# Two cross-attention layers and an MLP: folded values of three batches made during attention, MLP set-up and first loads reordered

## Chip, cores and metric

The kernel runs on one core of a Trainium2 chip. The metric is the device time of one execution in microseconds (us); less is better.

## The reference

Two cross-attention blocks over one context, each with an appended bias key and value, and then an MLP with exact GELU. Everything is float32. There are 4 batches of 512 rows of 512, a context of 64 rows per batch, 16 heads of 128, and 2048 hidden units.

```python
def _cross_attention(q_in, kv_in, wq, bq, wk, bk, wv, bv, wo, bo, bias_k, bias_v):
    qh = (q_in @ wq + bq).reshape(b, q_len, H, K)
    kh = (kv_in @ wk + bk).reshape(b, t, H, K)
    vh = (kv_in @ wv + bv).reshape(b, t, H, K)
    kh = jnp.concatenate([kh, jnp.broadcast_to(bias_k, (b, 1, H, K))], axis=1)
    vh = jnp.concatenate([vh, jnp.broadcast_to(bias_v, (b, 1, H, K))], axis=1)
    logits = jnp.einsum('bqhk,bthk->bhqt', qh, kh) / scale
    weights = jax.nn.softmax(logits, axis=-1)
    ctx = jnp.einsum('bhqt,bthk->bqhk', weights, vh).reshape(b, q_len, H * K)
    return ctx @ wo + bo

for each of two layers:
    h = _layer_norm(x, ln_scale, ln_offset)
    x = x + _cross_attention(h, ctx_2048, ...)
h = _layer_norm(x, ln_mlp_scale, ln_mlp_offset)
x = x + jax.nn.gelu(h @ w_fc1 + b_fc1, approximate=False) @ w_fc2 + b_fc2
```

## The kernel before

The 2048 rows are 16 tiles of 128, four tiles to a batch. In each layer TensorE first makes the keys, a matrix M from wq and the keys (so that logits are one product of the normalised rows), the values, and then the folded values, which are values times wo. There are 32 products of folded values per layer (8 pairs of heads, 4 batches), and each is split into two halves of float16: ScalarE writes the high half and VectorE writes the low half out of the PSUM bank. All 32 are made after the logits of tiles 0 and 1, through six banks, and then the loop over tiles runs the logits of tile i and the attention of tile i-2. In the MLP, fc1 of hidden block n+1 stands ahead of fc2 of block n on TensorE; between them ScalarE applies GELU, GpSimd makes the high half and VectorE the low half. Each engine runs its own instructions in program order, so the order of the calls below fixes what waits for what.

Of the kernel before, what the change touches and what calls it, by code (L numbers as in the profile page):

```python
# [36 lines left out]
VW_BANKS = 6  # L37
# [13 lines left out]
def program(nc, x_d, ctx_d, w_d, vec_d, rows_d, w12_d, y_d):  # L51
    with ExitStack() as ctx:
# [96 lines left out]
        vw_bank = [kvp[0][:], kvp[1][:], acc[0][:], acc[1][:], pairs[0][:, 0:BLK], pairs[0][:, BLK:2 * BLK]]  # L149

        s_vec = sem("s_vec")
        s_ctx = sem("s_ctx")
        s_orow = sem("s_orow")
# [39 lines left out]
        s_vlo = sem("s_vlo")  # L193
        s_bn = sem("s_bn")
# [68 lines left out]

        def late_blocks(f):
            return range(2 * (f + MLP_AHEAD), min(2 * (f + MLP_AHEAD + 1), 2 * FC))

        @block.sync
        def _(sp):
# [54 lines left out]
            sp.dma_start(vec[:], vec_d).then_inc(s_vec, 16)  # L323
            sp.dma_start(cT, ctx_d.rearrange("p (c s) -> p c s", c=C)).then_inc(s_ctx, 16)
            load_wk(0, 0)
# [93 lines left out]
        def _(pool):  # L419
# [110 lines left out]
            for b in range(B):  # L530
                for f in range(FC):
                    n = FC * b + f
                    m = TPB * (b + 1) + f // 3
                    more = b + 1 < B and f < 12
                    if more and f % 3 == 0:
                        rstd_mlp(m)
                    if more and f % 3 == 2:
                        lo_mlp(m)
                    pool.wait_ge(s_gelu, n + 1)
                    if n >= 2:  # L540
                        pool.wait_ge(s_fc2, n - 1)
                    g.tensor_scalar(gh[:, f % 2, 0], g32[:, f % 2], up[:, UP_G:UP_G + 1], 1.0,  # L542
                                    ALU.mult, ALU.mult).then_inc(s_ghi, 1)
                    if more and f % 3 == 1:
                        affine_mlp(m)
                    if b == 0 and 8 <= f < 12:
                        add_crow_mlp(f - 8)
                    if b + 1 < B and f >= 12:
                        add_crow_mlp(TPB * (b + 1) + f - 12)

        @block.scalar
        def _(act):
# [53 lines left out]
            def vw_hi(l, j):  # L606
                for b in range(B):
                    k = B * (J * l + j) + b
                    act.wait_ge(s_vwmm, k + 1 if b == 0 else B * (J * l + j + 1))
                    a.activation(v16[:, b, j, 0], vw_bank[(B * j + b) % VW_BANKS], ACT.Copy,  # L610
                                 scale=up[:, UP_VW:UP_VW + 1]).then_inc(s_vhi, 1)
# [15 lines left out]

            for l in range(LAYERS):
# [18 lines left out]
                vw_hi(l, 0)  # L647
                vw_hi(l, 1)
                probs_hi(base)
                vw_hi(l, 2)  # L650
                exps(base + 1)
                vw_hi(l, 3)
                rows_hi(base + 3)
                for j in range(4, J):
                    vw_hi(l, j)
                act.wait_ge(s_crowmm, l + 1)
                a.activation(crow[:], acc[0][:], ACT.Copy).then_inc(s_crow, 1)
                for i in range(2, T):
                    probs_hi(base + i - 1)
                    exps(base + i)  # L660
                    if i + 2 < T:
                        rows_hi(base + i + 2)
                    if l == LAYERS - 1:
                        if i >= 8 and i % 2 == 0:
                            hi_mlp((i - 8) // 2)
                        if i == 15:
                            for k in range(MLP_AHEAD):
                                w_hi(k)
                probs_hi(base + T - 1)

            for k in range(MLP_AHEAD, 2 * MLP_AHEAD):
                w_hi(k)
            for b in range(B):
                for f in range(FC):
                    n = FC * b + f
                    if b + 1 < B and f < 12 and f % 3 == 2:
                        hi_mlp(TPB * (b + 1) + f // 3)
                    act.wait_ge(s_fc1, n + 1)
                    if n >= 2:
                        act.wait_ge(s_g, n - 1)  # L680
                    o = V_BFC1 + f
                    a.activation(g32[:, f % 2], kvp[f % 2][:], ACT.Gelu, scale=dn_f[:, 0:1],  # L682
                                 bias=vec[:, o:o + 1]).then_inc(s_gelu, 1)
                    if b == 0:
                        for k in late_blocks(f):
                            w_hi(k)

        @block.vector
        def _(dve):
# [102 lines left out]
            def vw_lo(l, j):  # L792
                for b in range(B):
                    k = B * (J * l + j) + b
                    dve.wait_ge(s_vhi, k + 1)
                    v.scalar_tensor_tensor(v16[:, b, j, 1], vw_bank[(B * j + b) % VW_BANKS], up[:, UP_VW:UP_VW + 1],  # L796
                                           v16[:, b, j, 0], ALU.mult, ALU.subtract).then_inc(s_vlo, 1)
# [34 lines left out]
            def tile_out(n):  # L832
                dve.wait_ge(s_pv, n + 1)
                dve.wait_ge(s_xc, n + 1)
                v.scalar_tensor_tensor(x[:, n % T, :], acc[n % 2][:], dn_vw[:, 0:1], x[:, n % T, :],
# [23 lines left out]
            for l in range(LAYERS):  # L859
# [54 lines left out]
                vw_lo(l, 0)  # L914
                tile_sums(base)
                vw_lo(l, 1)
                tile_top(base + 1)
                vw_lo(l, 2)
# [3 lines left out]
                vw_lo(l, 3)  # L922
                tile_sums(base + 1)
                for j in range(4, J):
                    vw_lo(l, j)
                for i in range(2, T):
# [3 lines left out]
                    probs_lo(base + i - 1)  # L930
                    if i + 2 < T:
# [14 lines left out]
                    tile_sums(base + i)  # L946
                    if i == 3:
# [17 lines left out]
            for k in range(MLP_AHEAD, 2 * MLP_AHEAD):  # L965
                w_lo(k)
            tile_out(ATT - 1)

            for b in range(B):
                for f in range(FC):  # L970
                    n = FC * b + f
                    m = TPB * (b + 1) + f // 3
                    more = b + 1 < B and f < 12
                    if more and f % 3 == 0:
                        stats_mlp(m)
                    dve.wait_ge(s_ghi, n + 1)
                    v.scalar_tensor_tensor(gh[:, f % 2, 1], g32[:, f % 2], up[:, UP_G:UP_G + 1], gh[:, f % 2, 0],  # L977
                                           ALU.mult, ALU.subtract).then_inc(s_g, 1)
                    if b == 0:
                        for k in late_blocks(f):  # L980
                            w_lo(k)
                    if more and f % 3 == 0:
                        norm_mlp(m)
# [9 lines left out]

        @block.tensor
        def _(pe):
            t_ = nc.tensor

            def kv_pair(l, phase, j):
                u = pair_no(l, phase, j)
                pe.wait_ge((s_wv if phase else s_wk)[j], 16 * (l + 1))  # L1000
                if u >= 2:
                    pe.wait_ge(s_kv, u - 1)
                for hh in range(2):
                    h = 2 * j + hh
                    w = wqv_at(h) if phase else wk_at(h)
                    for c in range(C):
                        last = t_.matmul(kvp[j % 2][:, hh * BS:(hh + 1) * BS], w[:, c * P:(c + 1) * P], cT[:, c, :],  # L1007
# [22 lines left out]

            def vw_pair(l, j):
                pe.wait_ge(s_wo[j], 16 * (l + 1))
                pe.wait_ge(s_kv, pair_no(l, 1, j) + 1)
                for b in range(B):
                    k = B * j + b
                    if k >= VW_BANKS:
                        pe.wait_ge(s_vlo, B * J * l + k - VW_BANKS + 1)
                    elif k < 2:
                        pe.wait_ge(s_kv, pair_no(l, 1, J))
                    elif k < 4:  # L1040
                        pe.wait_ge(s_qkb, H * (l + 1))
                    else:
                        pe.wait_ge(s_ls, 2 * (T * l + 1))
                    for par in range(2):
                        last = t_.matmul(vw_bank[k % VW_BANKS][par * S:(par + 1) * S, :],  # L1045
                                         v_at(2 * j + par)[:, b * S:(b + 1) * S], wo_at(2 * j + par),
                                         start=True, stop=True)
                    last.then_inc(s_vwmm, 1)

            def logits(n):  # L1050
# [6 lines left out]
                elif i == 2:  # L1057
                    pe.wait_ge(s_vlo, B * J * l + 30)
# [10 lines left out]
            def attend(n):  # L1069
# [4 lines left out]
                if i == 0:  # L1074
                    pe.wait_ge(s_vlo, B * J * (l + 1))
                    pe.wait_ge(s_crow, l + 1)
                if n >= 2:
                    pe.wait_ge(s_xr, n - 1)
                for half, vhalves in ((0, (0, 1)), (1, (0,))):
                    if half:  # L1080
                        pe.wait_ge(s_ptlo, 16 * (n + 1))
                    for j in range(J):
                        for vhalf in vhalves:
                            last = t_.matmul(acc[slot][:], pt_lo[:, j, :] if half else pt_hi[:, slot, j, :],  # L1084
# [37 lines left out]
            for l in range(LAYERS):  # L1122
                base = T * l
                pe.wait_ge(s_ctx, 16 * (l + 1))
# [69 lines left out]
```

## Time and profile before

| | |
|---|---|
| time, median of 3 runs | 938.87 us (938.5 to 941.97) |
| the profiled execution: its own time, its span | 938.3 us, 936.5 us |
| TensorE (PE) busy | 907.2 us, 97% of the span |
| VectorE (DVE) busy | 589.9 us, 63% |
| ScalarE (ACT) busy | 386.4 us, 41% |
| GpSimd (POOL) busy | 370.5 us, 40% |
| chain that ended last, by engine | PE 89%, DVE 6%, DMA 1% |

The busy times are sums over the span. The waits of an engine are the stretches in which it was idle, put down to the instruction or transfer that ended them. The chain of waits follows the work that ended last back to the start.

### The profile page before, as it was taken

What the parts mean: (1) busy time and instruction counts of PE and PEld (TensorE: products, weight loads), DVE (VectorE), ACT (ScalarE), POOL (GpSimd) and SP (SyncE); (2) the same over time, 40 slices, a digit from 0 to 9 for tenths busy, and PEclk for the clock granted to TensorE, in tenths of its full rate; (3) what the DMA queues carried; (4) which work ended last, traced back from release to release, by engine and by line L of the source; (5) the groups of instructions that cost most, each with busy time, mean ns of one, the idle gap of its engine ahead of it and who ended that gap; (6) DMA issues with size and microseconds to landing.
All of it is one profiled execution on the core that took longest, in us unless ns stands there. A gap on an engine that the chain in (4) does not pass through costs nothing.

```text
span 936.5 us, 12061 instructions
## 1 busy us (share of the span) xinstructions
PE 907.2 (97%) x4164; PEld 477.6 (51%) x4164; DVE 589.9 (63%) x987; ACT 386.4 (41%) x1012; POOL 370.5 (40%) x399
## 2 busy tenths in 40 slices
PE   7999989999999999989999999899999999999998
PEld 6888524444445888723444444344444444444443
DVE  5988697877766798877778886657532242233112
ACT  1473485555553176275555665344212111111111
POOL 0094124554431058113556664336535335341111
PEclk9999999999999999999999999999999999999999
DMA  9954332346876535211345577510010110101001
GB/s 326 346 174 147 99 93 46 71 78 128 191 171 184 203 119 174 68 35 23 72 77 106 113 160 176 199 22 12 12 57 12 23 45 15 21 12 46 1 1 45
DMA packets 147074, 91.33 MB, mean 98 GB/s; under 512 B 120387, under 2 KB 120515, under 8 KB 145989
## 3 DMA queue, kind: packets, MB, share of 16 engines
q1 hardware_dynamic: 147012, 90.56, 36.4%
q8 instruction: 33, 0.54, 0.2%
q14 instruction: 29, 0.23, 0.1%
HBM read 56.99 MB, written 4.19 MB: 65 GB/s over the span
## 4 chain that ended last, share of the span: by engine, by line
PE 89%; DVE 6%; DMA 1%; issue 1%; ACT 1%; POOL 1%; SPq 0%; DVEq 0%; POOLq 0%
PE pair L1114 17%; PE pair L1064 17%; PE kvp L1099 17%; PE acc L1084 16%; PE kvp L1007 12%; PE pair L1027 5%; DVE vreg L796 2%; PE acc L1019 1%; PE kvp L1045 1%; PE pair L1045 1%; PE acc L1045 1%; DVE tot L817 1%; DVE x L991 1%; DVE mreg L749 1%; DMA mreg<-weights_dram 1%
## 5 line engine op out<-in xcount | busy, mean ns | idle before, releaser
L977 DVE SCALAR_TENSOR_TENSOR qk_bias<-qk_bias,up 128x512 f16<-128x512 f32 x64 | 72.3, 1129 | 205.7 <-POOL qk_bias L542 205.7
L1114 PE MATMUL pair<-mreg,qk_bias 128*128 128x512 f16 x768 | 177.6, 381 | 7.8 <-DVE qk_bias L977 7.8
L1064 PE MATMUL pair<-mreg,hT 128*128 128x512 f16 x768 | 170.6, 379 | 1.1 <-issue 1.1
L682 ACT ACTIVATE qk_bias<-kvp,vec,dn_f 128x512 f32<-128x512 f32 x64 | 49.8, 778 | 213.6 <-PE kvp L1099 213.1
L1099 PE MATMUL kvp<-mreg,vreg 128*128 128x512 f16 x576 | 132.1, 379 | 0.0
L1114 PEld LDWEIGHTS pair<-mreg,qk_bias 128*128 128x128 f16 x768 | 75.1, 98 | 100.6 <-DVE qk_bias L977 10.0
L619 ACT ACTIVATE ls<-ls,ntop 128x64 f32<-128x64 f32 x512 | 125.2, 333 | 0.0
L1064 PEld LDWEIGHTS pair<-mreg,hT 128*128 128x128 f16 x768 | 75.0, 98 | 92.7 <-issue 2.7
L1084 PE MATMUL acc<-vreg,pt_hi 128*128 128x512 f16 x512 | 115.7, 379 | 0.6 <-DMA pt_hi<-ph 0.6
L542 POOL TENSOR_SCALAR qk_bias<-qk_bias,up 128x512 f16<-128x512 f32 x64 | 45.4, 710 | 161.6 <-ACT qk_bias L682 160.9
L1099 PEld LDWEIGHTS kvp<-mreg,vreg 128*128 128x128 f16 x576 | 56.4, 98 | 68.0
L1084 PEld LDWEIGHTS acc<-vreg,pt_hi 128*128 128x128 f16 x512 | 50.0, 98 | 61.2 <-DMA pt_hi<-ph 1.1
L459 POOL TENSOR_TENSOR x<-x,crow 128x512 f32<-128x512 f32 x32 | 40.3, 1268 | 99.8 <-DVE xh L774 79.8
L469 POOL TENSOR_TENSOR ls<-ls,tot 128x1024 f32<-128x1024 f32 x32 | 61.2, 1913 | 45.9 <-DVE tot L823 45.9
L626 ACT ACTIVATE ph<-ls 128x1024 f16<-128x1024 f32 x32 | 33.9, 1058 | 101.0 <-POOL ls L469 101.0
L806 DVE SCALAR_TENSOR_TENSOR ls<-pair,dn_l,qk_bias 128x512 f32<-128x512 f32 x64 | 45.4, 716 | 38.1 <-PE pair L1064 38.0
L437 POOL TENSOR_TENSOR xs<-xh,xs 128x512 f16<-128x512 f32 x32 | 37.3, 1166 | 75.5 <-ACT xs L585 61.4
L1007 PE MATMUL kvp<-ls,mreg 128*128 128x256 f32 x256 | 57.9, 389 | 7.0 <-DMA mreg<-weights_dram 6.7
L1027 PE MATMUL pair<-mreg,vreg 128*128 128x256 f32 x256 | 60.6, 380 | 2.1 <-DVE mreg L749 2.1
L1084 PE MATMUL acc<-vreg,pt_lo 128*128 128x512 f16 x256 | 60.5, 379 | 0.0
L1007 PEld LDWEIGHTS kvp<-ls,mreg 128*128 128x128 f32 x256 | 49.9, 196 | 14.7 <-issue 6.6
L749 DVE SCALAR_TENSOR_TENSOR mreg<-pair,msc,mreg 128x256 f16<-128x256 f32 x128 | 52.9, 477 | 6.8 <-ACT mreg L575 6.5
(103 smaller groups left out, 1185.7 us busy)
## 6 DMA issues: line engine op xcount, KB each, us to landing
vreg<-weights_dram SPq DMA_DIRECT2D x48, 512.0 KB, 6.1
mreg<-weights_dram SPq DMA_DIRECT2D x16, 512.0 KB, 5.1
ls<-w_dram SPq DMA_DIRECT2D x32, 256.0 KB, 3.5
x<-x_dram SPq DMA_DIRECT2D x4, 1024.0 KB, 5.8
vreg<-w_dram SPq DMA_DIRECT2D x4, 1024.0 KB, 5.4
mreg<-w_dram SPq DMA_DIRECT2D x4, 1024.0 KB, 6.9
y_dram<-x SPq DMA_DIRECT2D x16, 256.0 KB, 2.1
ls<-ctxT_dram SPq DMA_DIRECT2D x2, 512.0 KB, 4.1
```

Of the source, the lines that this page charges most:

```text
L469: g.tensor_tensor(v, v, tot[:, n % 2, :].unsqueeze(2).to_broadcast([P, H, S]), ALU.mult).then_inc(s_prob, 1)
L542: g.tensor_scalar(gh[:, f % 2, 0], g32[:, f % 2], up[:, UP_G:UP_G + 1], 1.0, ALU.mult, ALU.mult).then_inc(s_ghi, 1)
L619: last = a.activation(ls[:, slot, at], ls[:, slot, at], ACT.Exp, bias=ntop[:, slot, h:h + 1])
L682: a.activation(g32[:, f % 2], kvp[f % 2][:], ACT.Gelu, scale=dn_f[:, 0:1], bias=vec[:, o:o + 1]).then_inc(s_gelu, 1)
L749: last = v.scalar_tensor_tensor(m16[:, h, :, c, 1, :], pairs[h % 2][:, c * BS:(c + 1) * BS].rearrange("p (b s) -> p b s", b=B), msc[:, h / ...
L977: v.scalar_tensor_tensor(gh[:, f % 2, 1], g32[:, f % 2], up[:, UP_G:UP_G + 1], gh[:, f % 2, 0], ALU.mult, ALU.subtract).then_inc(s_g, 1)
L1007: last = t_.matmul(kvp[j % 2][:, hh * BS:(hh + 1) * BS], w[:, c * P:(c + 1) * P], cT[:, c, :], start=(c == 0), stop=(c == C - 1))
L1027: last = t_.matmul(pairs[h % 2][:, c * BS:(c + 1) * BS], wqv_at(h)[:, c * P:(c + 1) * P], k_at(h), start=True, stop=True)
L1064: last = t_.matmul(pairs[slot][:, grp * BLK:(grp + 1) * BLK], hT[:, slot, half * C + c, :], m16[:, grp * GH:(grp + 1) * GH, b, c, mhalf, : ...
L1084: last = t_.matmul(acc[slot][:], pt_lo[:, j, :] if half else pt_hi[:, slot, j, :], v16[:, b, j, vhalf], start=(j == 0 and half + vhalf == ...
L1099: last = t_.matmul(kvp[f % 2][:], w[:, whalf, c * P:(c + 1) * P], rows[:, :, half * C + c, :], start=(c == 0 and whalf + half == 0), stop= ...
L1114: last = t_.matmul(pairs[q // 2][:, (q % 2) * BLK:(q % 2 + 1) * BLK], gh[:, f % 2, half, q * P:(q + 1) * P], w[:, whalf], start=(f == 0 an ...
```

## The change

Of the folded values, only the 8 products of batch 0 are still made ahead of the tile loop, through three banks. The 24 of batches 1 to 3 are made in the iterations i = 2 to 5, two pairs of heads to an iteration: three products after the logits of tile i, three after the attention of tile i-2, in one set of three banks. The attention of all tiles then accumulates in one bank instead of two in turn. The product that makes `crow` moves ahead of the folded values. On VectorE and ScalarE the splits, and the softmax of tile 1, are put into a new order to match.

In the MLP the splits of hidden block 0 come ahead of the residual add of the last attention tile, of two weight blocks and of the row statistics of the next batch, and in the later batches ahead of the previous batch's output adds. The first loads are cut into pieces on two queues: two heads of wk on SyncE's, four pieces of the context and then the vectors on ScalarE's.

```diff
-VW_BANKS = 6
+VW_BANKS = 3
...
-        vw_bank = [kvp[0][:], kvp[1][:], acc[0][:], acc[1][:], pairs[0][:, 0:BLK], pairs[0][:, BLK:2 * BLK]]
+        vw_first = [kvp[0][:], kvp[1][:], acc[0][:]]
+        vw_rest = [kvp[0][:], kvp[1][:], acc[1][:]]
...
+        def rest_after(i):
+            return (2 * (i - 2), 2 * (i - 2) + 1) if 2 <= i < 2 + J // 2 else ()
...
-            sp.dma_start(vec[:], vec_d).then_inc(s_vec, 16)
-            sp.dma_start(cT, ctx_d.rearrange("p (c s) -> p c s", c=C)).then_inc(s_ctx, 16)
-            load_wk(0, 0)
+            for h in range(2):
+                sp.dma_start(mreg[:, h, 0:BLK], w_d[0, WK, h]).then_inc(s_wk0[h], 16)
             load_wk(0, 1)
             load_orow(0)
...
                     more = b + 1 < B and f < 12
-                    if more and f % 3 == 0:
-                        rstd_mlp(m)
                     if more and f % 3 == 2:
                         lo_mlp(m)
                     pool.wait_ge(s_gelu, n + 1)
...
                         pool.wait_ge(s_fc2, n - 1)
                     g.tensor_scalar(gh[:, f % 2, 0], g32[:, f % 2], up[:, UP_G:UP_G + 1], 1.0,
                                     ALU.mult, ALU.mult).then_inc(s_ghi, 1)
+                    if more and f % 3 == 0:
+                        rstd_mlp(m)
                     if more and f % 3 == 1:
...
             def vw_hi(l, j):
-                for b in range(B):
-                    k = B * (J * l + j) + b
-                    act.wait_ge(s_vwmm, k + 1 if b == 0 else B * (J * l + j + 1))
-                    a.activation(v16[:, b, j, 0], vw_bank[(B * j + b) % VW_BANKS], ACT.Copy,
-                                 scale=up[:, UP_VW:UP_VW + 1]).then_inc(s_vhi, 1)
+                act.wait_ge(s_vwmm, J * l + j + 1)
+                a.activation(v16[:, 0, j, 0], vw_first[j % VW_BANKS], ACT.Copy,
+                             scale=up[:, UP_VW:UP_VW + 1]).then_inc(s_vhi, 1)
+
+            def rest_hi(l, j):
+                act.wait_ge(s_umm, J * l + j + 1)
+                for b in range(1, B):
+                    a.activation(v16[:, b, j, 0], vw_rest[b - 1], ACT.Copy,
+                                 scale=up[:, UP_VW:UP_VW + 1]).then_inc(s_uhi, 1)
...
+            for c in range(C):
+                act.dma_start(cT[:, c, :], ctx_d[:, c * BS:(c + 1) * BS]).then_inc(s_ctx0[c], 16)
+            act.dma_start(vec[:], vec_d).then_inc(s_vec, 16)
...
                 exps(base)
                 act.wait_ge(s_vwsc, l + 1)
                 act.wait_ge(s_csum, H * (l + 1))
-                vw_hi(l, 0)
-                vw_hi(l, 1)
+                for j in range(J // 2):
+                    vw_hi(l, j)
                 probs_hi(base)
-                vw_hi(l, 2)
+                for j in range(J // 2, J - 1):
+                    vw_hi(l, j)
+                rows_hi(base + 3)
+                vw_hi(l, J - 1)
+                act.wait_ge(s_crowmm, l + 1)
+                a.activation(crow[:], acc[1][:], ACT.Copy).then_inc(s_crow, 1)
                 exps(base + 1)
-                vw_hi(l, 3)
-                rows_hi(base + 3)
-                for j in range(4, J):
-                    vw_hi(l, j)
-                act.wait_ge(s_crowmm, l + 1)
-                a.activation(crow[:], acc[0][:], ACT.Copy).then_inc(s_crow, 1)
                 for i in range(2, T):
                     probs_hi(base + i - 1)
+                    for j in rest_after(i)[:1]:
+                        rest_hi(l, j)
                     exps(base + i)
+                    for j in rest_after(i)[1:]:
+                        rest_hi(l, j)
...
+                    if n == 0:
+                        w_hi(MLP_AHEAD)
+                    if n == 1:
+                        w_hi(MLP_AHEAD + 1)
+                        w_hi(MLP_AHEAD + 2)
+                        for k in late_blocks(0):
+                            w_hi(k)
+                    if b == 0 and f:
...
-                v.scalar_tensor_tensor(x[:, n % T, :], acc[n % 2][:], dn_vw[:, 0:1], x[:, n % T, :],
+                v.scalar_tensor_tensor(x[:, n % T, :], acc[0][:], dn_vw[:, 0:1], x[:, n % T, :],
...
-                vw_lo(l, 0)
                 tile_sums(base)
-                vw_lo(l, 1)
-                tile_top(base + 1)
-                vw_lo(l, 2)
+                for j in range(J // 2):
+                    vw_lo(l, j)
                 probs_lo(base)
                 norm_rows(base + 3)
                 row_stats(base + 4)
-                vw_lo(l, 3)
+                for j in range(J // 2, J):
+                    vw_lo(l, j)
+                tile_top(base + 1)
                 tile_sums(base + 1)
-                for j in range(4, J):
-                    vw_lo(l, j)
                 for i in range(2, T):
                     late = last_layer and i >= 6
                     q = (i - 6) // 2
                     tile_top(base + i)
                     probs_lo(base + i - 1)
+                    for j in rest_after(i)[:1]:
+                        rest_lo(l, j)
                     if i + 2 < T:
                         norm_rows(base + i + 2)
                     if i + 3 < T:
...
                         else:
                             norm_mlp(q)
                     tile_sums(base + i)
+                    for j in rest_after(i)[1:]:
+                        rest_lo(l, j)
                     if i == 3:
                         col = UP_W2 if last_layer else UP_W1
                         power(gm[:, gm_layer(l) + 6:gm_layer(l) + 7], col)
...
             w_lo(2)
             probs_lo(ATT - 1)
             tile_out(ATT - 2)
-            for k in range(MLP_AHEAD, 2 * MLP_AHEAD):
-                w_lo(k)
-            tile_out(ATT - 1)
-
-            for b in range(B):
-                for f in range(FC):
-                    n = FC * b + f
-                    m = TPB * (b + 1) + f // 3
-                    more = b + 1 < B and f < 12
-                    if more and f % 3 == 0:
-                        stats_mlp(m)
-                    dve.wait_ge(s_ghi, n + 1)
-                    v.scalar_tensor_tensor(gh[:, f % 2, 1], g32[:, f % 2], up[:, UP_G:UP_G + 1], gh[:, f % 2, 0],
-                                           ALU.mult, ALU.subtract).then_inc(s_g, 1)
-                    if b == 0:
-                        for k in late_blocks(f):
-                            w_lo(k)
-                    if more and f % 3 == 0:
-                        norm_mlp(m)
+            w_lo(MLP_AHEAD)
+
+            def g_lo(n):
+                slot = n % 2
+                dve.wait_ge(s_ghi, n + 1)
+                v.scalar_tensor_tensor(gh[:, slot, 1], g32[:, slot], up[:, UP_G:UP_G + 1], gh[:, slot, 0],
+                                       ALU.mult, ALU.subtract).then_inc(s_g, 1)
+
+            def batch_out(b):
                 for q in range(TPB):
                     i = TPB * b + q
                     if q < TPB - 1:
...
                     v.scalar_tensor_tensor(x[:, i, :], pairs[q // 2][:, (q % 2) * BLK:(q % 2 + 1) * BLK], dn_f[:, 1:2],
                                            x[:, i, :], ALU.mult, ALU.add).then_inc(s_y, 1)
 
+            for b in range(B):
+                for f in range(FC):
+                    n = FC * b + f
+                    m = TPB * (b + 1) + f // 3
+                    more = b + 1 < B and f < 12
+                    g_lo(n)
+                    if n == 0:
+                        tile_out(ATT - 1)
+                        w_lo(MLP_AHEAD + 1)
+                        w_lo(MLP_AHEAD + 2)
+                    if b and f == 0:
+                        batch_out(b - 1)
+                    if more and f % 3 == 0:
+                        stats_mlp(m)
+                    if b == 0:
+                        for k in late_blocks(f):
+                            w_lo(k)
+                    if more and f % 3 == 0:
+                        norm_mlp(m)
+            batch_out(B - 1)
...
-                pe.wait_ge((s_wv if phase else s_wk)[j], 16 * (l + 1))
+                if u:
+                    pe.wait_ge((s_wv if phase else s_wk)[j], 16 * (l + 1) - (16 if phase == 0 and j == 0 else 0))
                 if u >= 2:
                     pe.wait_ge(s_kv, u - 1)
                 for hh in range(2):
                     h = 2 * j + hh
                     w = wqv_at(h) if phase else wk_at(h)
+                    if u == 0:
+                        pe.wait_ge(s_wk0[hh], 16)
                     for c in range(C):
+                        if u == 0 and hh == 0:
+                            pe.wait_ge(s_ctx0[c], 16)
...
+            def vw_product(bank, j, b):
+                for par in range(2):
+                    last = t_.matmul(bank[par * S:(par + 1) * S, :], v_at(2 * j + par)[:, b * S:(b + 1) * S],
+                                     wo_at(2 * j + par), start=True, stop=True)
+                return last
+
             def vw_pair(l, j):
                 pe.wait_ge(s_wo[j], 16 * (l + 1))
-                pe.wait_ge(s_kv, pair_no(l, 1, j) + 1)
-                for b in range(B):
-                    k = B * j + b
-                    if k >= VW_BANKS:
-                        pe.wait_ge(s_vlo, B * J * l + k - VW_BANKS + 1)
-                    elif k < 2:
-                        pe.wait_ge(s_kv, pair_no(l, 1, J))
-                    elif k < 4:
-                        pe.wait_ge(s_qkb, H * (l + 1))
-                    else:
-                        pe.wait_ge(s_ls, 2 * (T * l + 1))
-                    for par in range(2):
-                        last = t_.matmul(vw_bank[k % VW_BANKS][par * S:(par + 1) * S, :],
-                                         v_at(2 * j + par)[:, b * S:(b + 1) * S], wo_at(2 * j + par),
-                                         start=True, stop=True)
-                    last.then_inc(s_vwmm, 1)
+                if j >= VW_BANKS:
+                    pe.wait_ge(s_vlo, J * l + j - VW_BANKS + 1)
+                elif j < 2:
+                    pe.wait_ge(s_kv, pair_no(l, 1, J))
+                else:
+                    pe.wait_ge(s_qkb, H * (l + 1))
+                vw_product(vw_first[j % VW_BANKS], j, 0).then_inc(s_vwmm, 1)
+
+            def rest_pair(l, j):
+                if j:
+                    pe.wait_ge(s_ulo, (B - 1) * (J * l + j))
+                else:
+                    pe.wait_ge(s_vlo, J * (l + 1))
+                    pe.wait_ge(s_crow, l + 1)
+                for b in range(1, B):
+                    last = vw_product(vw_rest[b - 1], j, b)
+                last.then_inc(s_umm, 1)
...
+                if i == TPB:
+                    pe.wait_ge(s_ulo, (B - 1) * J * (l + 1))
+                if n >= 1:
+                    pe.wait_ge(s_xr, n)
...
                 logits(base + 1)
+                pe.wait_ge(s_csum, H * (l + 1))
+                pe.wait_ge(s_qkb, H * (l + 1))
+                t_.matmul(acc[1][:], ones[:, 0:1].to_broadcast([P, P]), crow[:], start=True, stop=True).then_inc(s_crowmm, 1)
                 for j in range(J):
                     vw_pair(l, j)
-                pe.wait_ge(s_csum, H * (l + 1))
-                pe.wait_ge(s_vlo, B * J * l + 27)
-                t_.matmul(acc[0][:], ones[:, 0:1].to_broadcast([P, P]), crow[:], start=True, stop=True).then_inc(s_crowmm, 1)
                 for i in range(2, T):
                     logits(base + i)
+                    for j in rest_after(i)[:1]:
+                        rest_pair(l, j)
                     attend(base + i - 2)
+                    for j in rest_after(i)[1:]:
+                        rest_pair(l, j)
                 attend(base + T - 2)
             fc1(0, 0)
             fc1(0, 1)
```

## Rows read from the trace of the kernel before

**Rows 1.** Waits of TensorE, whole span: total us, times, longest us.

```profile
PE pair L1114 <- DVE qk_bias L977: 7.8, 3, 4.6
PE kvp L1007 <- DMA mreg<-weights_dram: 6.7, 1, 6.7
PE acc L1045 <- DVE vreg L796: 3.5, 2, 1.8
PE kvp L1045 <- DVE vreg L796: 2.7, 2, 1.4
```

**Rows 2.** The page's costliest groups: the exponentials.

```profile
L619 ACT ACTIVATE ls<-ls,ntop 128x64 f32<-128x64 f32 x512 | 125.2, 333 | 0.0
```

**Rows 3.** Chain of waits: start us, us, what; fold of layer 0, start of the MLP.

```profile
124.28 2.06 DVE vreg L796 x3
...
601.50 4.26 PE pair L1114 x12
605.76 2.59 PE kvp L1099 x12
```

More of the change, by code:

```diff
@@ L148, in program @@
         acc = [ctx.enter_context(nc.psum_tensor(f"acc{s}", [P, BLK], F32)) for s in range(2)]
-        vw_bank = [kvp[0][:], kvp[1][:], acc[0][:], acc[1][:], pairs[0][:, 0:BLK], pairs[0][:, BLK:2 * BLK]]
+        vw_first = [kvp[0][:], kvp[1][:], acc[0][:]]
+        vw_rest = [kvp[0][:], kvp[1][:], acc[1][:]]
         s_vec = sem("s_vec")
         s_ctx = sem("s_ctx")
+        s_ctx0 = [sem(f"s_ctx0_{c}") for c in range(C)]
+        s_wk0 = [sem(f"s_wk0_{h}") for h in range(2)]
         s_orow = sem("s_orow")
@@ L193, in program @@
         s_vlo = sem("s_vlo")
+        s_umm = sem("s_umm")
+        s_uhi = sem("s_uhi")
+        s_ulo = sem("s_ulo")
         s_bn = sem("s_bn")
@@ L669, in _ @@
                 probs_hi(base + T - 1)
-            for k in range(MLP_AHEAD, 2 * MLP_AHEAD):
-                w_hi(k)
             for b in range(B):
@@ L792, in vw_lo, with rest_lo @@
             def vw_lo(l, j):
-                for b in range(B):
[L794 to L797, printed above, removed]
+                dve.wait_ge(s_vhi, J * l + j + 1)
+                v.scalar_tensor_tensor(v16[:, 0, j, 1], vw_first[j % VW_BANKS], up[:, UP_VW:UP_VW + 1],
+                                       v16[:, 0, j, 0], ALU.mult, ALU.subtract).then_inc(s_vlo, 1)
+            def rest_lo(l, j):
+                for b in range(1, B):
+                    dve.wait_ge(s_uhi, (B - 1) * (J * l + j) + b)
+                    v.scalar_tensor_tensor(v16[:, b, j, 1], vw_rest[b - 1], up[:, UP_VW:UP_VW + 1],
+                                           v16[:, b, j, 0], ALU.mult, ALU.subtract).then_inc(s_ulo, 1)
             def tile_top(n):
@@ L964, in _ @@
             tile_out(ATT - 2)
-            for k in range(MLP_AHEAD, 2 * MLP_AHEAD):
-                w_lo(k)
-            tile_out(ATT - 1)
-            for b in range(B):
-                for f in range(FC):
-                    n = FC * b + f
-                    m = TPB * (b + 1) + f // 3
-                    more = b + 1 < B and f < 12
-                    if more and f % 3 == 0:
-                        stats_mlp(m)
-                    dve.wait_ge(s_ghi, n + 1)
-                    v.scalar_tensor_tensor(gh[:, f % 2, 1], g32[:, f % 2], up[:, UP_G:UP_G + 1], gh[:, f % 2, 0],
-                                           ALU.mult, ALU.subtract).then_inc(s_g, 1)
-                    if b == 0:
-                        for k in late_blocks(f):
-                            w_lo(k)
-                    if more and f % 3 == 0:
-                        norm_mlp(m)
+            w_lo(MLP_AHEAD)
[5 more added lines that the diff above has]
+            def batch_out(b):
                 for q in range(TPB):
@@ L1029, in m_head @@
                 last.then_inc(s_mmm, 1)
+            def vw_product(bank, j, b):
[3 more added lines that the diff above has]
+                return last
             def vw_pair(l, j):
                 pe.wait_ge(s_wo[j], 16 * (l + 1))
-                pe.wait_ge(s_kv, pair_no(l, 1, j) + 1)
-                for b in range(B):
-                    k = B * j + b
-                    if k >= VW_BANKS:
-                        pe.wait_ge(s_vlo, B * J * l + k - VW_BANKS + 1)
-                    elif k < 2:
-                        pe.wait_ge(s_kv, pair_no(l, 1, J))
-                    elif k < 4:
-                        pe.wait_ge(s_qkb, H * (l + 1))
-                    else:
-                        pe.wait_ge(s_ls, 2 * (T * l + 1))
-                    for par in range(2):
-                        last = t_.matmul(vw_bank[k % VW_BANKS][par * S:(par + 1) * S, :],
-                                         v_at(2 * j + par)[:, b * S:(b + 1) * S], wo_at(2 * j + par),
-                                         start=True, stop=True)
-                    last.then_inc(s_vwmm, 1)
+                if j >= VW_BANKS:
[11 more added lines that the diff above has]
+                    pe.wait_ge(s_crow, l + 1)
+                for b in range(1, B):
+                    last = vw_product(vw_rest[b - 1], j, b)
+                last.then_inc(s_umm, 1)
             def logits(n):
@@ L1056, in logits @@
                     pe.wait_ge(s_mlo, 2 * H * (l + 1))
-                elif i == 2:
-                    pe.wait_ge(s_vlo, B * J * l + 30)
                 if i >= 2:
@@ L1074, in attend @@
                 if i == 0:
-                    pe.wait_ge(s_vlo, B * J * (l + 1))
+                    pe.wait_ge(s_vlo, J * (l + 1))
                     pe.wait_ge(s_crow, l + 1)
-                if n >= 2:
-                    pe.wait_ge(s_xr, n - 1)
+                if i == TPB:
+                    pe.wait_ge(s_ulo, (B - 1) * J * (l + 1))
+                if n >= 1:
+                    pe.wait_ge(s_xr, n)
                 for half, vhalves in ((0, (0, 1)), (1, (0,))):
@@ L1083, in attend @@
                         for vhalf in vhalves:
-                            last = t_.matmul(acc[slot][:], pt_lo[:, j, :] if half else pt_hi[:, slot, j, :],
+                            last = t_.matmul(acc[0][:], pt_lo[:, j, :] if half else pt_hi[:, slot, j, :],
                                              v16[:, b, j, vhalf], start=(j == 0 and half + vhalf == 0),
@@ L1123, in _ @@
                 base = T * l
-                pe.wait_ge(s_ctx, 16 * (l + 1))
+                if l:
+                    pe.wait_ge(s_ctx, 16 * l)
                 for j in range(J):
```

## The prediction

> TensorE is busy 97% of the span, and the change takes no product away from it, so only its waits can move. They are few: 7.8 us for the low half of GELU ahead of fc2, 6.7 us for the first weights, and 6.2 us ahead of the folded values, in both layers together [rows 1].
>
> In the MLP the longest of the three fc2 waits, 4.6 us, sits behind the residual add and the statistics that the change moves back, and the first 12 products of fc2 after it took 4.26 us where 12 of fc1 took 2.59 [rows 1, 3]. I expect most of both back, but the low half of block 1 now queues behind weight splits and becomes the next wait, so 4.7 us. The other two waits, 3.2 us together, stand at batch boundaries and should go [rows 1]. Smaller first loads should start TensorE about 1.5 us earlier. Together that gains 9.4 us.
>
> The fold gives some back. The wait of 6.2 us does not vanish: three banks hold three products, and VectorE reaches its first low half only after the exponentials of tile 0, 16 of 0.333 us, and their sum [rows 1, 2]. Its last four come behind the softmax work of tile 0. Worse, the softmax of tile 1 now starts only after all eight splits. Its exponentials (5.3 us), its sums and its probabilities must pass before VectorE splits the first three products of the rest (2.06 us), and TensorE waits there, about 4 us per layer by my walk through the orders [rows 2, 3]. I count 4 us lost per layer, 8 us in all.
>
> The sum is 938.9 - 9.4 + 8 = 937.5 us. The strongest way to slower: each new wait of some 4 us is followed by slow products as at fc2, 1.7 us more, and the waits are 2 us longer than I reckon, at two places in each layer, which gives about 947 us [rows 3].
>
> I predict 937.5 us, range 928 to 946; faster 0.32, same 0.44, slower 0.24.

## The result, and the profile after

The changed kernel takes 943.78 us in the median (941.71 to 949.38, 8 runs) against 938.92 us for the kernel before: 1.0047 times as long, with a 95% interval of 1.0026 to 1.0068. The forecast was 937.5 us, a slight gain.

Waits of TensorE in the changed kernel, whole span (total us, times, longest us):

```profile
PE kvp L1052 <- DMA ls<-ctxT_dram: 7.1, 3, 4.2
PE kvp L1078 <- DVE vreg L823: 6.4, 2, 3.2
PE kvp L1078 <- DVE vreg L817: 4.5, 2, 2.3
PE pair L1072 <- DVE mreg L772: 3.2, 2, 2.1
PE pair L1166 <- DVE qk_bias L999: 2.4, 1, 2.4
```

and two more of the kernel before, beside [rows 1]:

```profile
PE pair L1027 <- DVE mreg L749: 2.1, 2, 1.1
PE pair L1045 <- DVE vreg L796: 1.0, 2, 0.5
```

Against [rows 1] the wait of fc2 for the low half of GELU fell from 7.8 to 2.4 us. The first loads kept TensorE waiting 7.1 us instead of 6.7, and now for the context instead of the weights. The waits of the old fold were 7.2 us, 6.2 in [rows 1] and the 1.0 shown here; the new fold has 10.9 us (6.4 + 4.5).

The chain of waits of the changed kernel (start us, us, what), with the pieces that answer to [rows 3]:

```profile
2.13 8.33 DMA ls<-ctxT_dram
10.51 28.48 PE kvp L1052 x122
58.78 3.62 PE pair L1072 x8
...
142.83 2.51 PE kvp L1078 x8
...
155.28 5.29 PE acc L1136 x24
160.57 1.87 PE kvp L1078 x8
163.29 5.29 PE pair L1114 x24
...
200.63 5.18 PE acc L1136 x24
...
620.62 4.06 PE pair L1166 x12
```

The last piece of the context landed at 10.46 us (2.13 + 8.33). The 24 products of a tile's logits or attention take 5.29 us while folded values are made between them, and 5.18 us afterwards, as in the kernel before. The first fc2 products after the remaining MLP wait still take 4.06 us; in [rows 3] those after the longest wait took 4.26.

The profiled execution of the changed kernel is the slowest of its eight, 949.38 us (span 947.3 us against 936.5), so its account is larger than the difference of the medians. By the starts of the same pieces of work in the two chains (the stretches between these rows are equal in both):

| stretch | before, us | after, us | difference |
|---|---|---|---|
| to the end of the keys of layer 0 | 36.5 | 39.0 | +2.5 |
| M of layer 0 | 35.9 | 38.5 | +2.7 |
| end of the logits of tile 1 to the logits of tile 6, layer 0 | 75.3 | 79.8 | +4.6 |
| the same, layer 1 | 75.3 | 79.9 | +4.6 |
| logits of tile 6 to the end of the attention of tile 15, layer 0 | 121.5 | 122.9 | +1.4 |
| logits of tile 6, layer 1, to the attention of tile 14 | 104.3 | 104.7 | +0.5 |
| attention of tile 14, layer 1, to fc2 of block 2 | 32.3 | 30.3 | -2.0 |
| from there to the end | 323.0 | 319.6 | -3.3 |

The last two rows are the gain of the MLP's order, all others are losses. In M the wait for VectorE grew from 1.1 to 2.1 us, and the eight products behind it took 3.62 us; in the kernel before the same eight took 1.97 us. The longer wait comes from one small VectorE instruction, which makes `msc`. In the changed kernel it began 0.02 us after a multiply on GpSimd and ended with it:

```profile
56.25 1.26 POOL L488 TENSOR_TENSOR crow<-crow,ph 128x512 f32<-128x512 f32 x1
56.27 1.26 DVE L762 TENSOR_SCALAR msc<-vec,up 128x4 f32<-128x4 f32 x1
```

In the kernel before it began at 53.80 us, 0.06 us ahead of that multiply, and took 0.23 us. Kernels below whose first loads are as before show the long form too, the fold alone in both layers (1.22 and 1.13 us). So this part of M's loss is a matter of tenths of a microsecond in timing, and it is not shown to belong to any part of the change.

### The profile page after: what moved, and what is told of

It reads as the page before. It is cut to its first block, busy times and chain, and to the rows that moved or that the text cites. A ratio compares the mean times of both kernels' runs of the same rounds, so it can differ in the third digit from the quotient of the medians.

```text
span 947.3 us, 12068 instructions
## 1 busy us (share of the span) xinstructions
PE 917.7 (97%) x4164; PEld 477.7 (50%) x4164; DVE 593.9 (63%) x987; ACT 386.9 (41%) x1012; POOL 375.5 (40%) x399
## 4 chain that ended last, share of the span: by engine, by line
PE 87%; DVE 5%; ACT 2%; DMA 2%; POOL 1%; issue 1%; ACTq 0%; DVEq 0%; POOLq 0%
PE kvp L1151 16%; PE pair L1166 16%; PE pair L1114 16%; PE acc L1136 15%; PE kvp L1052 11%; PE pair L1072 5%; PE kvp L1078 4%; PE acc L1078 2%; PE acc L1064 1%; ACT ls L631 1%; DMA ls<-ctxT_dram 1%; DVE ls L833 1%; DVE top L836 1%; DVE mreg L772 1%; DMA pt_lo<-ph 0%
## 5 line engine op out<-in xcount | busy, mean ns | idle before, releaser
L467 POOL TENSOR_TENSOR x<-x,crow 128x512 f32<-128x512 f32 x32 | 42.8, 1347 | 86.8 <-DVE xh L797 86.8
L1052 PE MATMUL kvp<-ls,mreg 128*128 128x256 f32 x256 | 59.8, 396 | 7.1 <-DMA ls<-ctxT_dram 7.1
```

## The experiments

Theory: the change is three independent parts, and the fold and the first loads lose more than the MLP's order wins. Rivals: the fold is the whole loss; the parts disturb each other. Ratios are against runs of the kernel before on the same chip, with 95% intervals.

### One part at a time

Each kernel is the kernel before with one part of the diff: the fold (the folded values, the single attention bank, `crow` first), the first loads, or the MLP's order. A fourth is the changed kernel without its first loads.

The fold alone:

> The kernel before with the new fold of the values alone: loads and MLP as before. Theory 1 (the fold is the whole loss): the profile of the changed kernel shows 80.0 us from the end of the logits of tile 1 to the logits of tile 6 where the kernel before took 75.2, and 1.3 us more at the end of layer 0, so about +10.5 us, 949 us. Theory 2 (the fold costs about what the prediction said, and the first loads cost the rest): +5 to +8 us, 944 to 947 us.

948.33 us against 940.65 in the same series, ratio 1.0088 (1.0075 to 1.0102). Waits of TensorE in this kernel:

```profile
PE kvp L1053 <- DVE vreg L814: 5.8, 2, 3.2
PE kvp L1053 <- DVE vreg L808: 4.5, 2, 2.3
PE pair L1047 <- DVE mreg L763: 4.0, 2, 2.0
PE acc L1111 <- DVE x L853: 1.9, 2, 0.9
```

The waits on splits are 10.3 us; in the kernel before they are 7.2 us. The single attention bank adds 1.9 us at the ends of the two layers, where two attentions follow each other. M's waits are 4.0 us here instead of 2.1, by the two long `msc` instructions; they stand ahead of the fold and need not be its doing. A loss of 7.7 us between the medians is theory 2's size near its upper end.

The first loads alone:

```diff
-            sp.dma_start(vec[:], vec_d).then_inc(s_vec, 16)
-            sp.dma_start(cT, ctx_d.rearrange("p (c s) -> p c s", c=C)).then_inc(s_ctx, 16)
-            load_wk(0, 0)
+            for h in range(2):
+                sp.dma_start(mreg[:, h, 0:BLK], w_d[0, WK, h]).then_inc(s_wk0[h], 16)
...
+            for c in range(C):
+                act.dma_start(cT[:, c, :], ctx_d[:, c * BS:(c + 1) * BS]).then_inc(s_ctx0[c], 16)
+            act.dma_start(vec[:], vec_d).then_inc(s_vec, 16)
```

> The kernel before with the new first loads alone. Theory 1 (fold is the whole loss): -1.5 to 0 us. Theory 2 (first loads cost): +2.5 us, since the last piece of the context landed at 10.46 us in the changed kernel where TensorE before began at 6.67 us, and up to +5 us if the longer wait in the M stage belongs to it: 941.5 to 944 us. A wide spread between runs is expected if the landing time of that piece varies.

943.24 us, ratio 1.0027 (1.0014 to 1.0041), with runs from 940.25 to 946.37: a loss, as theory 2 had it. Its profile has the long wait and the slow products in M as well (2.0 and 3.54 us).

The MLP's order alone:

> The kernel before with the new MLP order alone. By the profile of the changed kernel the batch boundaries give back 3.3 us and the first block about 2.0 us (fc2 of block 0 starts 4.7 us sooner, but fc2 of block 1 then waits 2.4 us and its products run slow): -5.3 us, 933.6 us. Rival (the order as the prediction priced it, 4.7 us at the first block and 3.2 at the boundaries): -7.9 us, 931 us. Rival (nothing gained because TensorE catches up anyway): 939 us.

933.75 us, ratio 0.9930 (0.9918 to 0.9941), about 6.5 us won. Between the forecast's 7.9 and the 5.3 read off the profile. One wait is left. Products of TensorE, then the chain, then GpSimd's timeline at that place:

```profile
605.53 4.45 PE L1130 MATMUL pair<-mreg,qk_bias 128*128 128x512 f16 x12 [2.35 <-DVE qk_bias L975]
```

```profile
598.04 0.75 DVE x L840
598.80 0.66 DVE vreg L846
599.46 0.66 DVE mreg L846
600.12 0.62 DVE stats_m L784
...
601.71 0.94 POOL rstd_m L443
...
602.75 0.97 POOL qk_bias L540
...
603.74 1.75 DVE qk_bias L975
```

```profile
603.67 1.25 POOL L448 TENSOR_TENSOR xh<-xh,vreg 128x512 f32<-128x512 f32 x1
```

GpSimd makes the high half of block 1 only after the row statistics of the next batch, and those stand on VectorE behind the residual add and two weight splits. The low half then took 1.75 us instead of some 0.75 us, with GpSimd's multiply running beside it.

The changed kernel with the first loads of before:

> The changed kernel with the first loads put back as before. If the first loads cost 2.5 to 5 us it takes 939 to 941 us; if they cost nothing, 943.8 us as the changed kernel; if they gain 1.5 us as predicted, 945.3 us.

941.88 us, ratio 1.0023 (1.0010 to 1.0036): fold and MLP together. The three parts add: 0.88 + 0.27 - 0.70 = +0.45%, and the change as a whole measured +0.47%. There is no sign that they disturb each other.

### Why the fold loses

The softmax of tile 1 taken ahead, in the new fold alone:

```diff
                 probs_hi(base)
+                exps(base + 1)
                 for j in range(J // 2, J - 1):
...
-                exps(base + 1)
...
+                tile_top(base + 1)
                 tile_sums(base)
...
+                tile_sums(base + 1)
                 for j in range(J // 2, J):
                     vw_lo(l, j)
-                tile_top(base + 1)
-                tile_sums(base + 1)
...
                 for j in range(J):
+                    if j == J // 2:
+                        logits(base + 2)
                     vw_pair(l, j)
```

> The new fold alone, with the softmax of tile 1 taken ahead: its logits are read before the sums of tile 0, its exponentials come after the high half of tile 0's probabilities, and TensorE runs the logits of tile 2 between the fourth and the fifth early product. Theory (the fold loses by the late softmax of tile 1 and by waits on the last early splits): the waits of 2.3 and 3.2 us per layer mostly go, some 4 us per layer, 8 us in all: 940 us against 948.3 with the new fold alone. Rival (the loss is the extra turns between float32 and float16 products, 0.5 us in each of 4 iterations per layer, and the single bank of the attention): the waits go but 2 to 3 us at most are won, 945 to 948 us.

941.00 us, ratio 1.0010 (0.9999 to 1.0021), 7 us less than the new fold alone. Its waits:

```profile
PE kvp L1053 <- DVE vreg L808: 5.1, 4, 1.6
...
PE acc L1111 <- DVE x L853: 0.9, 1, 0.9
```

The exponentials of a tile, in ScalarE's timeline of the changed kernel, take less than 16 times their listed mean:

```profile
112.72 3.91 ACT L631 ACTIVATE ls<-ls,ntop 128x64 f32<-128x64 f32 x16
```

In the kernel with the softmax taken ahead the waits on splits are halved, and now lie below those of the kernel before, yet the kernel is no faster than it. Its profiled span is 2.2 us longer (938.7 against 936.5) with 2.1 us less of waits in all (23.7 against 25.8). So a second cost of some 4 us remains. The rows of the changed kernel's chain above show it, beside two float32 products of the kernel before in an unbroken row:

```profile
135.55 1.72 PE kvp L1045 x8
```

In the changed kernel one round of logits, attention and two stops of three folded products is 16.02 us (5.29 + 5.29 + 2 x 2.72, from 155.28 to 171.31), where two times 24 float16 products at 5.18 us and six float32 products at 0.86 us make 15.52 us. That is 0.5 us in each of four iterations of two layers, 4 us in all. The round is as long (16.03 us) in the kernel with the softmax taken ahead. What a turn costs is measured here; whether the type or the shape of the products makes it dear is open.

A kernel without these turns, the old fold with four banks, so that the logits of tile 2 can run in its middle:

```diff
-VW_BANKS = 6
+VW_BANKS = 4
...
-        vw_bank = [kvp[0][:], kvp[1][:], acc[0][:], acc[1][:], pairs[0][:, 0:BLK], pairs[0][:, BLK:2 * BLK]]
+        vw_bank = [kvp[0][:], kvp[1][:], acc[0][:], acc[1][:]]
...
+                    if j == J // 2:
+                        logits(base + 2)
                     vw_pair(l, j)
```

> The kernel before, whose 32 products of folded values stay ahead of the tile loop, but through four banks instead of six, so that TensorE runs the logits of tile 2 after the 16th of them, and with the product for crow ahead of them. It makes no more turns between float32 and float16 products than one per layer. Theory (the waits on the splits can be filled with one step of ready work, and only the turns and the single bank make the new fold dear): of 4.2 us waits per layer about 1.5 remain, 5 us won, 935 us. Rival (VectorE bounds this stretch, and fewer banks only move the waits): 939 to 941 us.

954.17 us, ratio 1.0141 (1.0120 to 1.0161): both expectations missed. TensorE's products:

```profile
140.84 1.08 PE L1045 MATMUL kvp<-vreg 128*64 128x512 f32 x4 [0.72 <-DVE vreg L796]
...
145.21 1.08 PE L1045 MATMUL kvp<-vreg 128*64 128x512 f32 x4 [0.72 <-DVE vreg L796]
```

Four products now take 4.37 us (140.84 to 145.21), where four in an unbroken row take 3.44. The halves of batches 1 to 3 are written over the values and over wo of the same pair of heads, so ScalarE must wait until all four products of a pair have read them. With four banks, nothing of the next pair but its first product can be made meanwhile. For the same reason the products can't be split one by one.

Six banks again, but the two of tile 1's logits instead of tile 0's; the logits of tile 2 and `crow` stand as in the last kernel:

```diff
-        vw_bank = [kvp[0][:], kvp[1][:], acc[0][:], acc[1][:], pairs[0][:, 0:BLK], pairs[0][:, BLK:2 * BLK]]
+        vw_bank = [kvp[0][:], kvp[1][:], acc[0][:], acc[1][:], pairs[1][:, 0:BLK], pairs[1][:, BLK:2 * BLK]]
...
+                tile_top(base + 1)
                 vw_lo(l, 0)
                 tile_sums(base)
                 vw_lo(l, 1)
-                tile_top(base + 1)
```

> The kernel before with its 32 products and six banks kept, but the two banks of tile 1's logits taken in place of tile 0's, so that TensorE can run the logits of tile 2 after the 16th product; the product for crow comes first. Theory (the old fold's 4.2 us of waits per layer can be filled with ready work without any further turn between float32 and float16): 2 to 3.5 us per layer, 4 to 7 us in all, 933.5 to 936.5 us. Rival (VectorE's 32 splits and two softmax tiles bound the stretch whatever TensorE does): 939 to 941 us.

937.64 us, ratio 0.9974 (0.9959 to 0.9988), some 2.4 us won; between the two expectations. Its waits around the fold:

```profile
PE acc L1084 <- issue: 5.9, 2, 2.9
...
PE acc L1047 <- DVE vreg L796: 0.4, 2, 0.2
```

The waits inside are gone. What is left is the first attention, 2.9 us per layer, which the profile names "issue": the last low halves end at 148.66 us and the attention begins at 148.76. Both kernels fill the waits with the logits of tile 2. With turns and the single bank the result is +0.10%, without them -0.26%: a difference of some 3.4 us, near the 4 us of the turns. The two kernels differ in more than the turns, so this supports the 4 us and does not isolate it.

### The MLP's second wait

```diff
-                    more = b + 1 < B and f < 12
+                    e = f - 1 if b == 0 else f
+                    more = b + 1 < B and 0 <= e < 12
...
-                    if more and f % 3 == 0:
+                    if more and e % 3 == 0:
```

The same shift stands in the row set-up on VectorE, GpSimd and ScalarE.

> The new MLP order alone, with the set-up of the next batch's rows in batch 0 one hidden block later on every engine, so that the halves of block 1 come ahead of the row statistics. Theory (the second wait is block 1's halves behind the statistics): the wait of 2.35 us and the slow products after it, 4.45 us for 12 where 2.59 is usual, go: 4 us less than the new MLP order alone, 929.5 us. Rival (the two or four weight splits are what block 1 waits for): 933 us as with the new MLP order alone.

930.72 us, ratio 0.9891 (0.9876 to 0.9906), 3.6 us less than the MLP's order alone. The weight splits are still ahead of block 1 and don't matter. TensorE's products, fc2 of blocks 0 and 1, with fc1 of block 2 between them left out:

```profile
596.68 2.75 PE L1133 MATMUL pair<-mreg,qk_bias 128*128 128x512 f16 x12
...
601.86 2.75 PE L1133 MATMUL pair<-mreg,qk_bias 128*128 128x512 f16 x12
```

No wait, and no slow products. The row set-up now meets the halves of block 2: its low half takes 1.75 us beside GpSimd's multiply and block 1's takes 0.75, but by then the wait is covered.

### Why the first loads lose

SyncE holds its further loads until the context is there:

```diff
+            for c in range(C):
+                sp.wait_ge(s_ctx0[c], 16)
             load_wk(0, 1)
```

> The new first loads alone, with SyncE holding its further loads back until the four pieces of the context have landed. Theory (the pieces come late because the many loads of the other queue share the same transfer engines): the last piece lands before 6 us instead of about 9 to 10.5, TensorE runs steadily from about 5.5 us, and what the later loads lose is small: 937 to 940 us. Rival (ScalarE's queue is slow to start or its four issues are): the last piece still lands after 8 us and the time is above 943 us.

943.58 us, ratio 1.0029 (1.0017 to 1.0041). From the chain of waits and from the waits of TensorE:

```profile
2.13 3.67 DMA ls<-ctxT_dram
...
35.94 10.65 DMA ls<-w_dram
```

```profile
PE pair L1038 <- DVE mreg L755: 5.3, 4, 2.5
PE kvp L1018 <- DMA ls<-ctxT_dram: 4.3, 1, 4.3
```

The last piece now lands 3.67 us after its issue instead of 8.33, and TensorE runs from 4.31 us on. The theory holds for the pieces. But the time is no better: M waits 5.3 us instead of 2.1 in the two layers together. Of these, 2.5 us are new in layer 0 and come from VectorE, which waits for the first load of `look_mag` (its reduction over the MLP's weights). So the keys end 0.7 us earlier than in the kernel before, and M ends 2.9 us later.

The pieces on SyncE's queue, between the heads of wk:

> The new first loads alone, but with the four pieces of the context on SyncE's queue between the two heads of wk; the vectors stay on ScalarE's queue. Theory (two queues share the engines, and one queue serves its loads nearly in order): the pieces land by about 5.5 us and TensorE starts 1 us sooner than in the kernel before, 937 to 939 us. Rival (small pieces are slow on any queue): the pieces land after 8 us, 942 us or more.

941.03 us, ratio 1.0013 (1.0001 to 1.0026), above the forecast. TensorE begins at 4.02 us instead of 6.67, but the keys end only 0.8 us earlier (35.66 against 36.50 us): the first 32 products took 9.73 us and the next waited 0.9 us for their weights. M then ends 1.5 us later than in the kernel before (73.85 against 72.35). Its waits are 5.0 us in both layers together, 1.0 of them behind the load of `look_mag`; 2.05 lie in layer 1, where `msc` is long once more.

That, and two loads of `look_mag` ahead of wo:

```diff
             load_x(0)
+            load_look(0, 0)
+            load_look(0, 1)
             for j in range(J):
                 load_wo(0, j)
```

> The first loads with the context's pieces on SyncE's queue, and the first two loads that look_mag reads put ahead of the eight loads of wo. Theory (the earlier start is lost again in the M stage, where VectorE waits for the first load of look_mag behind 4 MB of wo, 10.9 us from issue to landing): the waits of the M stage fall from 5.0 us to about 2, and the time is 1.5 to 2 us under the kernel before, 938.5 us. Rival (the stretch is bound by the transfers as a whole): the wait moves to wo or x and the time stays at 941 us.

938.62 us, ratio 0.9975 (0.9965 to 0.9985). The early start is kept in part: M of layer 0 ends at 71.38 us, 1.0 us earlier than in the kernel before. Its waits, of which M's fell less than expected, with 2.07 us again in layer 1:

```profile
PE kvp L1019 <- DMA ls<-ctxT_dram: 4.5, 2, 4.2
PE pair L1039 <- DVE mreg L756: 3.8, 3, 2.1
```

### Together

The first two of these kernels hold the MLP's order with the row set-up one block later and the fold with four banks; the second has the last kernel's first loads as well. The third leaves the fold as before, and the fourth has the fold with six banks and tile 1's logits.

> The new MLP order with the set-up one block later (930.7 us alone) together with four banks and the logits of tile 2 among the products of folded values. If both add up: 930.7 - 5 = 925.7 us; if the fold's part is nothing: 930.7 us.

943.44 us, ratio 1.0039 (1.0022 to 1.0056), where both expectations had a gain. The four banks spoil it, as they do alone: 0.9891 x 1.0141 = 1.0030.

> The same with the first loads on SyncE's queue and the first loads of look_mag ahead of wo: 1.5 to 2 us less, 924 us, if the earlier start can be kept; 926 us if not.

942.85 us, ratio 1.0019 (1.0005 to 1.0033): some 0.2% less by the first loads, and still spoiled by the four banks.

> The fold of the kernel before, the new MLP order with the set-up one block later, and the first loads on SyncE's queue with the first loads of look_mag ahead of wo. If both parts add up: 0.9891 times 0.9975 of the kernel before, 928 us; if the start's part is lost again: 930.5 us.

928.13 us, ratio 0.9871 (0.9848 to 0.9894). The parts add up: 0.9891 x 0.9975 = 0.9866.

> The same with the logits of tile 2 among the 32 products and six banks: 4 to 7 us less, 921 to 924 us, if the waits of the fold can be filled; 928 us if not.

927.37 us, ratio 0.9857 (0.9833 to 0.9881), the fastest kernel here. Whether the fold's part holds in it is open, since its interval overlaps that of the run before.

## Why the prediction was wrong

The change is slower by 0.47% (0.26 to 0.68%), where a gain of 0.15% was forecast. The main cause is the new fold: put alone into the kernel before, it made it 0.88% slower, 948.33 us. The split first loads alone cost 0.27% (943.24 us), and the MLP's order alone won 0.70% (933.75 us). The sum is +0.45%. In microseconds the forecast had -1.5 for the loads, -7.9 for the MLP and +8 for the fold; measured alone they are about +2.5, -6.5 and +8.3. So most of the miss, 4.0 us, lies in the first loads.

**The step that failed: the first loads.** The prediction had them start TensorE 1.5 us earlier and counted this as a gain; no row stood behind the 1.5 us. Alone they cost about 2.5 us. First, the context's pieces on ScalarE's queue come late: the last one landed 8.33 us after its issue, and TensorE ran without a break only from 10.51 us, where it had begun at 6.67; the keys of layer 0 ended 2.5 us later. With SyncE's further loads held back the same piece took 3.67 us, so the other queue's traffic delays it. The Trainium skill, DMA: Bandwidth & Descriptors, section "Queues, rings and completion order", says that both queues use the same 16 engines, which take turns between them packet by packet. The trace agrees, with 8.33 us beside that traffic and 3.67 us without it. Second, an early start alone is worth nothing. With the pieces on SyncE's queue TensorE began at 4.02 us, but the keys ended only 0.8 us earlier than before, and the next stage, the matrix M made from wq and the keys, ended 1.5 us later. TensorE waited there for VectorE, 1.0 us of it for a load queued behind 4 MB of wo; the time was 941.03 us, 0.13% above the kernel before. With two such loads put ahead of wo, M ended 1.0 us earlier than before, and the time was 938.62 us, 0.25% under it. The prediction priced the first wait and never asked what waits next.

**The MLP's first block was put too high.** The prediction had 4.7 us there and 3.2 us at the two batch boundaries. In the profiled execution the boundaries gave 3.3 us and the first block 2.0 us; the order alone won about 6.5 us in its runs. The prediction saw that the second hidden block, block 1, would be the next wait, but not its size: 2.35 us, and then 4.45 us for 12 products that usually take 2.59. It put that wait down to weight splits. The cause is the row statistics of the next batch, which stand ahead of block 1's high half: moved one block later, with the weight splits left where they are, they took wait and slow products with them, and the kernel took 930.72 us.

**The fold's loss was right in size partly by luck.** The prediction had 8 us, all of it waits; alone the fold cost about 8.3 us. The waits it named are there, 2.3 us per layer at the last early product and 3.2 us behind the late softmax of tile 1. It put the second at about 4 us. It took 16 exponentials for 5.3 us, where they take 3.9 because they overlap, and it left out VectorE's reading of tile 2's logits, 2.6 us, which stands ahead of the same splits. But the waits on splits grew only from 7.2 to 10.3 us, by 3.1 and not by 8. The rest is of kinds that its sum left out: about 4 us for turns between float32 and float16 products (0.5 us in each of eight iterations) and 1.9 us at the single attention bank, both read from the profiles. In the profiled execution of the fold alone, waits in M were 1.9 us longer too; they stand ahead of the fold and are not shown to be its own. The softmax of tile 1 taken ahead won 7 us and brought the fold only to +0.10% (941.00 us). The old fold with TensorE's waits filled by the logits of tile 2, and no turns, came to -0.26% (937.64 us).

**What held.** TensorE is the limit, no product was taken away, and the batch boundaries gave what their rows said.

The range, 928 to 946 us, held the time; the direction was wrong. The prediction's price for the strongest way to slower does not follow from its terms as they are written: 1.7 and 2 us at two places in each of two layers are 14.8 us, which gives 952 us and not 947.

## What to carry to other kernels

Ask of every wait that is to be removed which wait ends next: a start 2.6 us earlier was worth nothing until two loads for the next stage were moved ahead, too. Work taken out of one block and strewn between products of another type is not free on a busy TensorE (0.5 us for a round of four turns here); a wait is better filled with one ready step of the usual work, where the banks allow it. When a critical half moves ahead, move it ahead of everything on all engines that make it, also for the block after it.

## What the runs showed of the hardware

A short wait can cost as much again behind it. The windows of TensorE in the changed kernel (from:to, busy of PE, PEld, DVE, ACT, POOL, then the granted clock, DMA share, GB/s):

```profile
55.00:58.78 3.78, 1.69 (x8) 1.17 (x7) 3.50 (x12) 2.82 (x8) 3.61 (x5) 0.99 0.56 208
58.78:62.40 3.62, 3.62 (x9) 2.96 (x10) 2.79 (x7) 0.00 (x0) 3.45 (x5) 0.54 0.03 7
620.60:624.50 3.90, 3.88 (x13) 1.53 (x14) 2.30 (x2) 2.52 (x4) 3.16 (x3) 0.67 0.01 4
142.80:147.00 4.20, 4.17 (x13) 1.00 (x14) 3.70 (x7) 2.34 (x10) 3.73 (x5) 0.65 0.16 31
```

The last three rows begin after waits of 2.1, 2.4 and 3.2 us. There the granted clock was 0.54 to 0.67 of full, that is largely the lower level, 1.2 GHz. The same wait of 3.2 us in the kernel with the fold alone was followed by products at a granted clock of 1.00 (1.94 us for the eight that took 2.51 here), so it is not fixed by the length of the wait. Part of the spread between runs of one kernel goes with it: of the twelve runs with the first loads alone, the six with a mean granted clock of 0.998 took 940.25 to 942.63 us, and the six with 0.994 to 0.996 took 943.85 to 946.37 us.

VectorE stands still while GpSimd finishes. In the profile of the kernel before, 39 of the 64 low halves of GELU took about 0.75 us, and none of these began while a GpSimd instruction was running. The other 25 took 1.18 to 1.75 us, and each of them began while one was; so did the low half of block 1 in the new MLP order alone (1.75 us, begun 0.07 us after a multiply of 1.25 us). A VectorE instruction on 128x4 elements (`msc`, in the making of M) took 0.23 us where it began 0.06 us ahead of a GpSimd multiply, in the kernel before, and 1.26 us where it began 0.02 us after it, in the changed kernel. The Trainium skill, SBUF — State Buffer, section "SBUF: two separate sides", says that the two engines share a pair of ports, which one of them holds for a whole instruction. The trace agrees: the 1.26 us of `msc` end with the multiply.
